# A routed expert layer after cross attention on one core: three edits where the phases meet

## The chip, the cores and the metric

One core of one Trainium2 chip runs the whole kernel. The metric is the device time of one execution in microseconds (us); the median of three runs is shown. One further execution was recorded by the hardware profiler, and all rows below are from it.

## The reference

```python
x = x + xattn(layernorm(x), ctx, Wq, Wkv, Wout, bout)      # x: (2, 1024, 256), ctx: (2, 154, 256), 16 heads, causal mask
x = x + moe(layernorm(x), Wg, W1, W2)                      # 2048 tokens, 8 experts

def layernorm(x): return (x - mean(x)) / sqrt(var(x) + 1e-5)

def moe(xt, Wg, W1, W2):
    probs = softmax(xt @ Wg)                               # (2048, 8)
    sel = for each expert, its 256 tokens of highest probability
    tok2exp = the most probable expert of those that selected the token, else argmax(probs)
    for e in range(8):
        out += where(tok2exp == e, probs[:, e], 0) * (gelu(xt @ W1[e]) @ W2[e])     # W1: 256 x 512, W2: 512 x 256
```

All inputs and the output are float32.

## The kernel before, in words

The five engines (TensorE, VectorE, ScalarE, GpSimd, and SyncE for most of the DMA) each have an instruction stream of their own, written out by hand, and wait for each other on semaphores only. The order of the work is thus the order of the lines in each engine's block.

**Attention** takes the time up to about 231 us of the span: projections, then eight groups of four heads. The change does not touch it, except for one memset in GpSimd's opening lines.

**Between the layers** (231 to 254 us) TensorE multiplies by Wout (`wout`, L1255), VectorE adds the residual (`x1_row`, L1755) and takes the statistics of each of the 16 row tiles (`stats2` L1761, `mean2` L1768). After the last `mean2`, VectorE adds EPS to all variances into `ve` (L1832), ScalarE takes the square roots into `rstd` (L925) and then loads the table of Exp with a dummy activation (L926). VectorE inverts the roots and refines them by one Newton step (L1835 to L1838), scales the logits less their maxima (L1840, `lsub_done`), and ScalarE takes their exponentials (L928). In `below_top` (L1784) VectorE subtracts the maxima of the last four tiles.

**Routing** (254 to 285 us) chooses the 256 tokens of each expert by a search over digits of the probabilities, numbers all tokens by expert, and gives them to slots: 128 slots are one expert tile, `NS_MOST` = 20 tiles are always computed, and four more only if the counts ask for them. The token of each slot comes as a sum over TensorE products in PSUM bank 3 (`slots_ready`); VectorE adds its two parts to the table `slot_tok` of 24 columns (L1942, `idx_done`), then works on until `gate_v` (L1954), whose products give the gates. TensorE fills its waits with matmuls whose result nobody reads (`keep_running`, L1309); 28 of them stand ahead of the experts (L1367).

Rows of `token_rows` in HBM are 512 wide: the normalised row (256) and the row with the residual (256). GpSimd gathers the rows of a tile by an indirect DMA (`take`, L792: 128 rows of 2 KB into `xs_sb`, a ring of six) and scatters the result into the output (`give`, L800: rows of 1 KB out of `y_sb`, a ring of four). It issues six takes first and then, for each tile, waits for the result of VectorE, issues the take six tiles ahead and the give. A token index of 2048 (a slot without a token) is out of bounds and moves nothing.

**The experts** (285 to 364 us): for tile k TensorE transposes the normalised half of the rows (`ffn_xt`, L1369), multiplies by W1 (`ffn_w1`, L1377) and, after the gelu of ScalarE, by W2 (`ffn_w2`, L1390) into bank 6 or 7. It is written two tiles deep: `ffn_w1(k+1)`, `ffn_xt(k+2)`, `ffn_w2(k)`. ScalarE copies the W1 of the tile's expert (`ffn_w`), the transposed rows (`ffn_x`) and applies the gelu (`ffn_h`). VectorE copies the W2 (`ffn_v`) and forms gate times result plus residual (`ffn_y`, L1963). The kernel ends when SyncE has seen the last give land (L672).

```python
            keep_running(28)                                # L1367
            ...
            tiles: ffn_xt(0); keep_running(6); ffn_w1(0, first two chunks); ffn_xt(1); ffn_w1(0, the rest)
                   then for each k: ffn_w1(k + 1); ffn_xt(k + 2); ffn_w2(k)
```

## Time and profile before

| | |
|---|---|
| time, median of 3 runs | 368.13 us (367.52 to 368.17) |
| the profiled execution, its own time | 368.32 us |
| its span in the profile | 366.4 us |
| TensorE busy | 351.9 us, 96% of the span |
| ScalarE, VectorE, GpSimd busy | 264.4, 206.4, 125.1 us |
| chain that ended last | 78% of it in TensorE instructions |

The span runs from the first to the last recorded instruction; the execution's own time has 1.9 us around it. Busy time of TensorE holds the filler matmuls too, so a busy share of 96% does not say that it is useful work; the chain of waits and the timeline say what each stretch stands on. In a row of a timeline the numbers are start and duration in us, then engine, line, operation, output<-input by the program's names, shape and count, and in brackets the engine's idle time before it and what ended it. PEld is TensorE's weight load, POOL is GpSimd, and a name with a q (POOLq, SPq) is the engine's own instruction queue. `mid`, `pbuf`, `v_st` and `piece_f` are large buffers which the routing and the experts reuse under other names.

### The profile page before, as it was taken

How to read it: one execution, taken by the hardware profiler on the slowest of the kernel's cores; microseconds unless marked ns; L12 is line 12 of the kernel's file. 1: busy time of each engine (PE TensorE's matmuls, PEld its weight loads, DVE VectorE, ACT ScalarE, POOL GpSimd, SP SyncE). 2: the span in 40 equal slices, each digit the busy share in tenths (PEclk: the TensorE clock that was granted, in tenths of full speed). 3: DMA queues.
4: the chain of work that ended last, by engine and by line, in shares of the span. 5: the costliest groups of instructions: out<-in, count | busy, mean ns of one | idle time of the engine just before them, and what ended most of it. 6: DMA issues, size and time to landing. Idle time of an engine off the chain costs nothing.

```text
span 366.4 us, 11141 instructions
## 1 busy us (share of the span) xinstructions
PE 351.9 (96%) x4401; PEld 225.0 (61%) x4401; DVE 206.4 (56%) x707; ACT 264.4 (72%) x386; POOL 125.1 (34%) x220
## 2 busy tenths in 40 slices
PE   8999999999999999999999999998787999999995
PEld 7757547443434444443434444588666899999994
DVE  4999787554545545463545545598779232333322
ACT  2575564999999999999999999614881545545440
POOL 6455669101001313112031303711432646555523
PEclk9999999999999999999999999999999999999999
DMA  8624789413456482755546123700660521323200
GB/s 262 189 90 127 227 259 338 137 66 104 119 188 166 119 233 34 236 133 162 147 124 170 35 41 92 239 1 3 215 215 33 153 86 57 114 69 91 71 30 32
DMA packets 37327, 47.71 MB, mean 130 GB/s; under 512 B 8764, under 2 KB 26610, under 8 KB 37265
## 3 DMA queue, kind: packets, MB, share of 16 engines
q1 hardware_dynamic: 34368, 40.26, 37.1%
q0 software_dynamic: 2560, 6.30, 5.7%
q8 instruction: 39, 0.64, 0.7%
q10 hardware_dynamic: 337, 0.32, 0.3%
q14 instruction: 23, 0.19, 0.2%
HBM read 32.71 MB, written 13.81 MB: 127 GB/s over the span
## 4 chain that ended last, share of the span: by engine, by line
PE 78%; ACT 9%; DVE 6%; issue 2%; POOL 2%; DMA 1%; POOLq 0%
PE ps L1167 20%; PE ps L1143 19%; PE ps L1384 9%; PE ps L1396 9%; PE ps L1121 8%; ACT pbuf L892 7%; PE ps L1067 4%; PE ps L1036 2%; ACT v_st L941 1%; DVE stats L1764 1%; DVE xe L1759 1%; PE ps L1373 1%; DMA mid<-token_rows,slot_tok 1%; PE ps L1260 1%; POOL pbuf L778 1%
## 5 line engine op out<-in xcount | busy, mean ns | idle before, releaser
L892 ACT ACTIVATE pbuf<-ps 128x948 f32<-128x948 f32 (+2 forms) x192 | 167.5, 1028 | 0.1
L1728 DVE SCALAR_TENSOR_TENSOR pbuf<-pbuf,seen 128x128 f32<-128x128 f32 (+1 forms) x256 | 70.9, 309 | 65.6 <-ACT pbuf L892 64.9
L1143 PE MATMUL ps<-q_st,k_st 98*32 98x512 bf16 (+4 forms) x1920 | 100.0, 328 | 1.5 <-ACT pbuf L892 1.4
L1167 PE MATMUL ps<-pbuf,v_st 128*32 128x512 f32 (+4 forms) x1024 | 96.3, 472 | 0.0
L1143 PEld LDWEIGHTS ps<-q_st,k_st 98*32 98x32 bf16 x1920 | 46.7, 96 | 68.5 <-issue 27.3
L747 POOL TENSOR_TENSOR mid<-mid 64x256 f32<-64x256 f32 x28 | 20.2, 751 | 69.1 <-DVE pbuf L1721 50.9
L1167 PEld LDWEIGHTS ps<-pbuf,v_st 128*32 128x32 f32 x1024 | 27.3, 109 | 25.4 <-issue 10.5
L1384 PEld LDWEIGHTS ps<-mid,piece_f 128*128 128x128 f32 x320 | 38.7, 192 | 1.2 <-issue 0.3
L1384 PE MATMUL ps<-mid,piece_f 128*128 128x128 f32 x320 | 39.0, 275 | 0.2 <-issue 0.2
L1396 PE MATMUL ps<-pbuf,mid 128*128 128x256 f32 x160 | 37.7, 379 | 0.0
L977 ACT ACTIVATE mid<-ps 128x512 f32<-128x512 f32 x20 | 11.9, 597 | 34.5 <-PE ps L1384 34.5
L1969 DVE SCALAR_TENSOR_TENSOR mid<-ps,slot_gate,mid 128x256 f32<-128x256 f32 x20 | 9.7, 483 | 47.7 <-PE ps L1396 47.7
L1121 PE MATMUL ps<-mid,pbuf 128*128 128x512 f32 (+1 forms) x80 | 32.3, 540 | 0.0
L795 POOL DMA_INDIRECT mid<-token_rows,slot_tok x20 | 21.6, 1079 | 27.7 <-DVE mid L1969 21.5
L1396 PEld LDWEIGHTS ps<-pbuf,mid 128*128 128x128 f32 x160 | 28.9, 190 | 3.1
L715 POOL COPY v_st<-wts 32x16 f32<-32x16 f32 x32 | 6.1, 192 | 68.9 <-PE ps L1167 67.3
L804 POOL DMA_INDIRECT out<-mid,slot_tok x20 | 20.2, 1008 | 17.2 <-DVE mid L1969 12.2
L1312 PE MATMUL ps<-same_e,ones_b 128*128 128x128 bf16 x380 | 25.1, 219 | 0.0
L967 ACT COPY piece_f<-wts 128x1024 f32 x20 | 20.9, 1046 | 3.9 <-DVE more L1951 3.5
L1312 PEld LDWEIGHTS ps<-same_e,ones_b 128*128 128x128 bf16 x380 | 21.9, 98 | 0.2
L729 POOL TENSOR_TENSOR wts<-pbuf,wts 128x512 bf16<-128x512 f32 (+1 forms) x20 | 21.3, 1067 | 1.6
L868 ACT CAST wts<-ps 128x512 bf16<-128x512 f32 (+1 forms) x20 | 10.4, 524 | 15.1 <-PE ps L1121 15.1
(268 smaller groups left out, 386.8 us busy)
## 6 DMA issues: line engine op xcount, KB each, us to landing
wts<-in_L_ffn_W SPq DMA_DIRECT2D x16, 512.0 KB, 5.3
k_st<-k_cut SPq DMA_DIRECT2D x48, 147.2 KB, 3.0
q_st<-q_cut SPq DMA_DIRECT2D x48, 128.0 KB, 3.0
q_cut<-wts SPq DMA_DIRECT2D x8, 384.0 KB, 3.8
k_cut<-wts SPq DMA_DIRECT2D x8, 384.0 KB, 4.5
token_rows<-xe SPq DMA_DIRECT2D x4, 512.0 KB, 4.1
mid<-mid SPq DMA_DIRECT2D x28, 64.0 KB, 2.4
mid<-reciprocals SPq DMA_DIRECT2D x28, 64.0 KB, 2.3
```

Of the source, the lines that this page charges most:

```text
L729: nc.gpsimd.tensor_tensor(piece[:, i % NPIECES, 2, 0:w], rem[:, i % NREM, 0:w], piece[:, i % NPIECES, 1, 0:w], ALU.subtract).then_inc(low_ ...
L747: last = nc.gpsimd.tensor_tensor(mine, mine, den[at:at + GH * HD, n0:n0 + S // SCALE_CUTS], ALU.mult)
L795: pool.indirect_dma_start(xs_sb[k % XRING], None, rows_d[:, :], bass.IndirectOffsetOnAxis(slot_tok[:, k:k + 1], 0), bounds_check=T - 1, oo ...
L892: nc.scalar.activation(pbuf[:, s % 2, r, c0:end], st_ps[(s * GH + r) % NST][:, c0:end], ACT.Exp, scale=SCALE).then_inc(exp_done, 1)
L967: nc.scalar.copy(w1c_sb[k % 2], w1_sb[:, bass.ds(e * (KT * F), KT * F)]).then_inc(fw_done, 1)
L1121: last = nc.tensor.matmul(bk[:, 0:w], w_ap, xcT[:, b, k, c0:c0 + w], start=(k == 0), stop=(k == KT - 1))
L1143: last = nc.tensor.matmul(st_ps[(s * GH + r) % NST][c:c + 32, a:z], k_st[pa][:, r, t * P + c:t * P + c + 32], q_st[pa][:, r, q0 + a - c0:q ...
L1167: last = nc.tensor.matmul(o_ps[32 * r:32 * r + 32, a:z], v_st[pa][:, t, r, :], pbuf[:, s % 2, GH - 1 if t == SHORT else r, a + dc:z + dc], ...
L1312: nc.tensor.matmul(bank(4)[:, 0:P], ones_b[:, :], same_e[:, :], start=True, stop=True)
L1384: last = nc.tensor.matmul(bank(2 + k % 2)[:, c * P:(c + 1) * P], w1c_sb[k % 2][:, kk * F + c * P:kk * F + (c + 1) * P], xT_sb[k % 2][:, kk ...
L1396: last = nc.tensor.matmul(bank(6 + k % 2)[:, 0:D], hT_sb[k % 2][:, kk * P:(kk + 1) * P], w2c_sb[k % 2][:, kk * D:(kk + 1) * D], start=(kk ...
L1728: last = nc.vector.scalar_tensor_tensor(a, a, 3.0e38, seen[:, off:off + w], ALU.min, ALU.mult)
```

## The change

1. **Roots.** `mean2` now counts on a semaphore of its own, `mean2_done`, and ScalarE takes the root straight from the variances, with EPS as the bias operand (a column `eps_c`, filled once by GpSimd at the start). VectorE meanwhile adds EPS and takes the reciprocal of the variances, and reaches the same refined value as root times reciprocal, so that its own reciprocal no longer stands behind the root.
2. **First gather.** For tile 0 there is one more indirect DMA, ahead of the six: 128 half rows (the normalised 1 KB alone) into `first_x`, which is the last buffer of `y_sb`. Its index column `first_tok` is twice the token, formed by VectorE ahead of `slot_tok`. The full rows follow in the order 1, 2, 0, 3, 4, 5, and `ffn_xt(0)` reads `first_x`. The registers of the bounds are set once ahead of all of it, `give` counts its semaphore up before its wait and not behind it, and the fillers ahead of the experts are 14 in place of 28.
3. **Last tile.** `ffn_w2` of the last tile is cut into two halves of 128 columns, in banks 6 or 7 and 4, and VectorE forms the result in two halves too, the first while TensorE works on the second.

The declarations of semaphores are left out here:

```diff
--- before.py
+++ after.py
@@ -223,6 +223,7 @@
         stats = sb("stats", [P, TT, 6])
         mv = sb("mv", [P, TT, 2])
         ve = sb("ve", [P, TT])
+        eps_c = sb("eps_c", [P, 1])
...
@@ -432,6 +438,7 @@
         xT_sb = [work(D) for _ in range(2)]
         hT_sb = [work(F) for _ in range(2)]
         y_sb = [work(D) for _ in range(RING)]
+        first_x = y_sb[RING - 1]
...
+        first_tok = sb("first_tok", [P, 1], U32)
...
+            nc.gpsimd.memset(eps_c[:, :], EPS).then_inc(eps_made, 1)
...
@@ -786,29 +795,38 @@
             nc.gpsimd.tensor_copy(r_gs[:, 1, :], r_gate).then_inc(gate_cut, 1)
             pool.wait_ge(gate_cut, 3)
             nc.gpsimd.tensor_tensor(r_gs[:, 2, :], r_gate, r_gs[:, 1, :], ALU.subtract).then_inc(gate_cut, 1)
+            pair_end = pool.to_reg(T * XW // D - 1)
+            token_end = pool.to_reg(T - 1)
+            pool.wait_ge(rows_sent, 16 * 2 * (TT // 4))
+            pool.sem_inc(index_there, 1)
+            pool.wait_ge(first_done, 1)
+            pool.indirect_dma_start(first_x, None, rows_d.rearrange("t (h d) -> (t h) d", d=D),
+                                    bass.IndirectOffsetOnAxis(first_tok[:, 0:1], 0),
+                                    bounds_check=pair_end, oob_is_err=False).then_inc(first_in, 16)
             pool.wait_ge(idx_done, 1)
-            pool.wait_ge(rows_sent, 16 * 2 * (TT // 4))
 
             def take(k):
 
                 pool.sem_inc(index_there, 1)
                 pool.indirect_dma_start(xs_sb[k % XRING], None, rows_d[:, :], bass.IndirectOffsetOnAxis(slot_tok[:, k:k + 1], 0),
-                                        bounds_check=T - 1, oob_is_err=False).then_inc(xs_in[k % XRING], 16)
+                                        bounds_check=token_end, oob_is_err=False).then_inc(xs_in[k % XRING], 16)
 
             out_rows = out.rearrange("b s d -> (b s) d")
 
             def give(k):
 
+                pool.sem_inc(index_there, 1)
+                if k in (NS_MOST - 1, NS - 1):
+                    pool.wait_ge(y_first, 1 if k == NS_MOST - 1 else 2)
                 pool.wait_ge(fy_done, k + 1 + 2)
-                pool.sem_inc(index_there, 1)
                 pool.indirect_dma_start(out_rows, bass.IndirectOffsetOnAxis(slot_tok[:, k:k + 1], 0), y_sb[k % RING], None,
-                                        bounds_check=T - 1, oob_is_err=False).then_inc(sent[k % RING], 16)
-
-            for k in range(XRING):
+                                        bounds_check=token_end, oob_is_err=False).then_inc(sent[k % RING], 16)
+
+            for k in [1, 2, 0] + list(range(3, XRING)):
                 take(k)
             for k in range(NS_MOST):
-                pool.wait_ge(fy_done, k + 1 + 2)
                 if k + XRING < NS_MOST:
+                    pool.wait_ge(fy_done, k + 1 + 2)
                     take(k + XRING)
                 give(k)
...
@@ -919,10 +937,11 @@
             take_raw(0, 1)
             take_raw(1, 0)
             nc.scalar.activation(warm[:, 1:2], ones_b[0:1, 0:1], ACT.Sqrt)
+            act.wait_ge(eps_made, 1)
             take_back(0, 1)
             take_back(1, 0)
-            act.wait_ge(ve2_done, 1)
-            nc.scalar.activation(rstd[:, :], ve[:, :], ACT.Sqrt).then_inc(sqrt2_done, 1)
+            act.wait_ge(mean2_done, TT)
+            nc.scalar.activation(rstd[:, :], mv[:, :, 1], ACT.Sqrt, bias=eps_c[:, :]).then_inc(sqrt2_done, 1)
             nc.scalar.activation(warm[:, 2:3], ones_b[0:1, 0:1], ACT.Exp)
...
@@ -1364,13 +1383,17 @@
                 last = nc.tensor.matmul(bank(5)[:, 0:3 * NS], in_tile[t // RUN][:, :, t % RUN],
                                         gate_v[:, t, :, :].rearrange("p c n -> p (c n)"), start=(t == 0), stop=(t == TT - 1))
             last.then_inc(gates_ready, 1)
-            keep_running(28)
+            keep_running(14)
 
             def ffn_xt(k):
-                pe.wait_ge(xs_in[k % XRING], 16 * (k // XRING + 1))
+                if k == 0:
+                    pe.wait_ge(first_in, 16)
+                else:
+                    pe.wait_ge(xs_in[k % XRING], 16 * (k // XRING + 1))
                 pe.wait_ge(fx_done, k + 1)
+                rows = xs_sb[k % XRING] if k else first_x
                 for kk in range(KT):
-                    last = nc.tensor.transpose(bank(k % 2)[:, kk * P:(kk + 1) * P], xs_sb[k % XRING][:, kk * P:(kk + 1) * P],
+                    last = nc.tensor.transpose(bank(k % 2)[:, kk * P:(kk + 1) * P], rows[:, kk * P:(kk + 1) * P],
                                                ident[:, :])
                 last.then_inc(fx_ready, 1)
...
-            def ffn_w2(k):
+            def ffn_w2(k, cuts=1):
 
                 pe.wait_ge(fv_done, k + 1)
                 pe.wait_ge(fg_done, k + 1 + 2)
                 pe.wait_ge(fy_done, k + 1)
-                for kk in range(FT):
-                    last = nc.tensor.matmul(bank(6 + k % 2)[:, 0:D], hT_sb[k % 2][:, kk * P:(kk + 1) * P],
-                                            w2c_sb[k % 2][:, kk * D:(kk + 1) * D], start=(kk == 0), stop=(kk == FT - 1))
-                last.then_inc(fy_ready, 1)
+                w = D // cuts
+                for a in range(0, D, w):
+                    for kk in range(FT):
+                        last = nc.tensor.matmul(bank(4 if a else 6 + k % 2)[:, 0:w], hT_sb[k % 2][:, kk * P:(kk + 1) * P],
+                                                w2c_sb[k % 2][:, kk * D + a:kk * D + a + w], start=(kk == 0), stop=(kk == FT - 1))
+                    last.then_inc(fy_ready if a + w == D else fy_first, 1)
...
-                    ffn_w2(k)
+                    ffn_w2(k, 2 if k == k1 - 1 else 1)
...
-                nc.vector.bn_aggr(mv[:, WTILES[n], :], stats[:, WTILES[n], :]).then_inc(dve_step, 1)
-                steps[0] += 1
+                nc.vector.bn_aggr(mv[:, WTILES[n], :], stats[:, WTILES[n], :]).then_inc(mean2_done, 1)
...
@@ -1828,14 +1852,19 @@
             mean2(TT - 2)
             tops(WTILES[12], WTILES[15] + 1)
             mean2(TT - 1)
-            v.wait_ge(dve_step, steps[0])
-            nc.vector.tensor_scalar_add(ve[:, :], mv[:, :, 1], EPS).then_inc(ve2_done, 1)
+            v.wait_ge(mean2_done, TT)
+            seq(nc.vector.tensor_scalar_add(ve[:, :], mv[:, :, 1], EPS))
+            count(nc.vector.reciprocal(nt1[:, :], ve[:, :]))
+            inverted = steps[0]
             below_top(WTILES[12], WTILES[15] + 1)
             v.wait_ge(sqrt2_done, 1)
-            seq(nc.vector.reciprocal(rstd[:, :], rstd[:, :]))
-            seq(nc.vector.scalar_tensor_tensor(nt1[:, :], rstd[:, :], -0.5, rstd[:, :], ALU.mult, ALU.mult))
-            seq(nc.vector.tensor_tensor(nt1[:, :], nt1[:, :], ve[:, :], ALU.mult))
-            seq(nc.vector.scalar_tensor_tensor(rstd[:, :], nt1[:, :], 1.5, rstd[:, :], ALU.add, ALU.mult))
+            v.wait_ge(dve_step, inverted)
+            count(nc.vector.scalar_tensor_tensor(ve[:, :], rstd[:, :], -0.5, rstd[:, :], ALU.mult, ALU.mult))
+            squared = steps[0]
+            count(nc.vector.tensor_tensor(shift2[:, :], rstd[:, :], nt1[:, :], ALU.mult))
+            v.wait_ge(dve_step, squared)
+            seq(nc.vector.tensor_tensor(ve[:, :], ve[:, :], nt1[:, :], ALU.mult))
+            seq(nc.vector.scalar_tensor_tensor(rstd[:, :], ve[:, :], 1.5, shift2[:, :], ALU.add, ALU.mult))
...
@@ -1938,6 +1967,8 @@
             seq(nc.vector.tensor_scalar(r_nt, r_nt, TO_TILES, 1.0 / P, ALU.subtract, ALU.mult))
             count(nc.vector.tensor_tensor_scan(r_end, r_one[:, 0:E], r_nt, 0.0, ALU.mult, ALU.add))
             v.wait_ge(slots_ready, 1)
+            nc.vector.tensor_scalar(first_tok[:, :], bank(3)[:, 0:1], bank(3)[:, NS:NS + 1], XW / D, ALU.add,
+                                    ALU.mult).then_inc(first_done, 1)
             with nc.allow_low_precision(reason="sums of two whole numbers, at most 2 * T"):
                 nc.vector.tensor_reduce(slot_tok[:, :], bank(3)[:, 0:2 * NS].rearrange("p (c n) -> p n c", c=2), AX.X,
                                         ALU.add).then_inc(idx_done, 1)
...
-            def ffn_y(k):
-
-                v.wait_ge(fy_ready, k + 1 + 2)
+            def ffn_y(k, lasts=0):
+
+                a = 0
                 v.wait_ge(xs_in[k % XRING], 16 * (k // XRING + 1))
                 if k >= RING:
                     v.wait_ge(sent[k % RING], 16 * (k // RING))
-                nc.vector.scalar_tensor_tensor(y_sb[k % RING], bank(6 + k % 2)[:, 0:D], slot_gate[:, k:k + 1],
-                                               xs_sb[k % XRING][:, D:XW], ALU.mult, ALU.add).then_inc(fy_done, 1)
+                if lasts:
+                    a = D // 2
+                    v.wait_ge(fy_first, lasts)
+                    nc.vector.scalar_tensor_tensor(y_sb[k % RING][:, 0:a], bank(6 + k % 2)[:, 0:a], slot_gate[:, k:k + 1],
+                                                   xs_sb[k % XRING][:, D:D + a], ALU.mult, ALU.add).then_inc(y_first, 1)
+                v.wait_ge(fy_ready, k + 1 + 2)
+                nc.vector.scalar_tensor_tensor(y_sb[k % RING][:, a:], bank(4 if a else 6 + k % 2)[:, 0:D - a], slot_gate[:, k:k + 1],
+                                               xs_sb[k % XRING][:, D + a:XW], ALU.mult, ALU.add).then_inc(fy_done, 1)
...
-                    ffn_y(k)
+                    ffn_y(k, 0 if k < k1 - 1 else 1 if k1 == NS_MOST else 2)
```

## Rows read from the trace of the kernel before

**Rows 1.** Chain of waits in order of time (start, us, what), roots to exponentials.

```profile
251.01 0.18 DVE ve L1832
251.22 0.22 ACT rstd L925
251.45 1.28 ACT L926
252.85 0.30 ACT v_st L928
```

**Rows 2.** Timeline of the same stretch, three of VectorE's instructions.

```profile
250.80 0.17 DVE L1771 BATCH_NORM_AGGREGATE mv<-stats 128x2 f32<-128x6 f32 x1
...
251.46 0.25 DVE L1835 RECIPROCAL rstd<-rstd 128x16 f32<-128x16 f32 x1 [0.16 <-ACT rstd L925]
...
252.38 0.38 DVE L1840 TENSOR_TENSOR v_st<-v_st,rstd 128x128 f32<-128x128 f32 x1
```

**Rows 3.** Chain of waits in order of time, from the slot table to the second tile.

```profile
281.46 0.22 DVE slot_tok L1942
...
281.81 0.03 POOLq L795
...
284.25 4.26 DMA mid<-token_rows,slot_tok
288.56 0.44 PE ps L1373 x2
```

**Rows 4.** Timeline of the stretch between routing and experts.

```profile
276.96 0.16 DVE L1920 TENSOR_SCALAR v_st<-ps 128x1 f32<-128x1 f32 x1
...
282.51 1.34 DVE L1954 TENSOR_TENSOR mid<-mid,ps 128x1152 bf16<-128x1152 bf16 x1
282.69 1.25 POOL L795 DMA_INDIRECT mid<-token_rows,slot_tok  x1 [4.65 <-issue]
...
284.25 1.00 POOL L795 DMA_INDIRECT mid<-token_rows,slot_tok  x1 [0.31 <-issue]
284.47 1.73 PE L1312 MATMUL ps<-same_e,ones_b 128*128 128x128 bf16 x28
...
286.43 0.41 PE L1373 MATMUL ps<-ident,mid 128*128 128x128 f32 x2 [0.23 <-issue]
...
287.35 1.13 PE L1384 MATMUL ps<-mid,piece_f 128*128 128x128 f32 x8 [0.17 <-issue]
```

**Rows 5.** Landing after issue, us: the fifth take alone (L795), then the last three gives (L804).

```profile
DMA to landing us min/median/max: 3.3/3.3/3.3
DMA to landing us min/median/max: 2.1/2.1/2.1
```

**Rows 6.** DMA queues from 285.9 to 286.0 us: packets, MB, share of 16 engines.

```profile
q8 instruction: 1, 0.02, 62.9%
```

**Rows 7.** Timeline, two instructions of tiles 0 and 3 that need gathered rows.

```profile
293.67 0.48 DVE L1969 SCALAR_TENSOR_TENSOR mid<-ps,slot_gate,mid 128x256 f32<-128x256 f32 x1 [6.10 <-PE ps L1396]
295.14 0.25 PEld L1373 LDWEIGHTS ps<-ident,mid 128*128 128x128 f32 x2
```

**Rows 8.** Timeline of the tail.

```profile
362.01 0.98 POOL L804 DMA_INDIRECT out<-mid,slot_tok  x1 [2.54 <-DVE mid L1969]
362.34 0.48 DVE L1969 SCALAR_TENSOR_TENSOR mid<-ps,slot_gate,mid 128x256 f32<-128x256 f32 x1 [1.24 <-PE ps L1396]
363.73 0.98 POOL L804 DMA_INDIRECT out<-mid,slot_tok  x1 [0.75 <-issue]
```

**Rows 9.** Chain of waits in order of time, the last W1 and the last two W2.

```profile
357.06 1.78 PE ps L1384 x16
358.85 1.74 PE ps L1396 x8
...
361.24 0.03 POOLq L804
361.27 0.74 issue
```

**Rows 10.** Timeline, a VectorE instruction of 128x128 that reads PSUM.

```profile
277.73 0.29 DVE L1925 TENSOR_TENSOR pbuf<-ps,pbuf 128x128 f32<-128x128 f32 x1
```

**Rows 11.** SyncE's waits from 270 us on (waited for: us in total, times, longest).

```profile
SPq L672 <- DMA out<-mid,slot_tok: 82.5, 2, 81.0
```

**Rows 12.** The stretch 364.5 to 365 us: busy us by engine, TensorE's granted clock, DMA.

```profile
364.50:365.00 0.50, 0.00 (x0) 0.00 (x0) 0.00 (x0) 0.00 (x0) 0.21 (x1) 0.92 0.00 0
```

More of the change, by code:

```diff
@@ L271, in xattn_ffn @@
         dve_step = sem("dve_step")
+        eps_made = sem("eps_made")
         ve_done = sem("ve_done")
@@ L318, in xattn_ffn @@
         refined = sem("refined")
-        ve2_done = sem("ve2_done")
+        mean2_done = sem("mean2_done")
         sqrt2_done = sem("sqrt2_done")
@@ L358, in xattn_ffn @@
         index_there = sem("index_there")
+        first_done = sem("first_done")
+        first_in = sem("first_in")
         fx_ready = sem("fx_ready")
@@ L364, in xattn_ffn @@
         fv_done = sem("fv_done")
+        fy_first = sem("fy_first")
+        y_first = sem("y_first")
         fy_ready = sem("fy_ready")
```

## The prediction

> **What bounds it now.** I read the chain of waits in order of time first. From 288.56 us to the end it is TensorE's matmuls back to back, one tile after another, and the change leaves that stretch as it is. So each edit can only move when that run of matmuls begins, or shorten what stands behind it. The chain has three places that the edits touch. The first is the root: add, root, table load, exponential [rows 1]. The second is the head of the experts: slot table, GpSimd's queue, one gather of 4.26 us, and the transposes of the **second** tile [rows 3]. It is the second take that ends last there, not the one the change halves. The third is the tail: last VectorE instruction, last scatter, SyncE's wait for it [rows 8, 11]. The timeline then gives the instructions beside the chain, and the DMA views the landings.
>
> **Root.** Before, VectorE's last mean ends at 250.97 [rows 2], the add takes 251.01 to 251.18, the root starts at 251.22 and the Exp table 0.23 later [rows 1]. With the root on the means it starts where the add starts, 251.01, so root, table load and exponential come 0.21 to 0.22 earlier: the exponential at 252.63. VectorE has to have the scaled logits by then. Its new line from 251.01: add 0.18, reciprocal 0.25 [rows 2], three short steps at 0.17 to 0.18 with some 0.03 between all of them, scaling 0.38 [rows 2], together 1.50 and so 252.51 in place of 252.76. The subtraction of the last maxima starts before the reciprocal has left and costs at most 0.1. ScalarE thus ends last, by 0.1 or less. Bounds: 0.1 if VectorE's added waits show, 0.25 if both gain alike. I take **0.22**. All of routing stands on this chain, so it all comes earlier by this; the rows in HBM that the takes read are written by then, since ahead of the first take the chain shows the slot table and no DMA [rows 3]. The times below are in the clock of the trace before, without this shift.
>
> **Head, the first gather.** VectorE gets one instruction of 128x1 from PSUM, 0.16 us [rows 4]. It ends at about 281.62; the slot table and all behind it on VectorE (tile numbers, gate products) come about 0.07 later, since consecutive independent instructions overlap. GpSimd no longer waits for the 24 columns, and the counter and the register move are no longer between the wait and the DMA. From the register move to the start of the DMA instruction it took 0.85 at the first take (281.84 to 282.69) [rows 3, 4] and 0.74 at a give [rows 9], so the new gather starts at 282.38 to 282.5; I take 282.45, which is 0.24 earlier. Its instruction should again take longer than 1.00: the first took 1.25 and lay wholly beside VectorE's 1.34 us of gate products, the second 1.00 [rows 4]. This the trace shows as durations only; the Trainium skill, GPSIMD Engine Reference, Key points, gives it a cause: GpSimd and VectorE share SBUF interfaces, and VectorE instructions with two SBUF inputs or in a two-port mode contend. I take 1.2, ending at 283.65.
>
> When does it land? A full take lands 3.3 us after its start where nothing disturbs it, a give of half the bytes 2.1, the last three alike [rows 5]. The first take, with 0.25 of delay in its instruction, must have landed by 286.43, where its transposes begin [rows 4], so within 3.7. The half gather lies between 2.1 + 0.2 and 3.7, that is between 284.75 and 286.15. A read from HBM is more like a take than like a give, with less to move: I take 3.1, 285.55.
>
> TensorE: the 28 fillers take 1.73 [rows 4], so 14 take 0.86 away, and VectorE's 0.07 comes back. They end at 285.41 in place of 286.20; the transposes follow by some 0.15, at 285.6, hence 0.8 earlier. Filler, copy and the first half of W1 follow as before (287.35 plus 1.13 is 288.48 [rows 4]) and end at 287.65. Without the earlier landing, the shorter filler would be worth nothing.
>
> **Head, the second gather.** It decides. Its instruction starts 0.31 behind the end of the first [rows 4]: 283.95, in place of 284.25. It now lands after 4.26, while the fifth takes 3.3 [rows 3, 5]. Something held it: at 285.9, while it is in flight, one packet of the instruction queue (program code) takes 0.629 x 16 x 0.1 = 1.0 us of one of the 16 DMA engines that share the gather [rows 6], and the full first gather is ahead of it on the same engines. If it lands after 3.3 to 3.6 it is there at 287.25 to 287.55, before TensorE asks at 287.65; the gain is then TensorE's, **0.80**. If it again takes 4.26, it is there at 288.2 and the gain is 0.30. I take the first: half the bytes are ahead of it, and where the packet of code falls beside it is open.
>
> The rest of the order is covered. The full rows of tile 0 are fourth now: three more starts at 1.3 to 1.65 after 283.95 put them at about 286.7, landed by 290.3; VectorE wants them at 293.67 less the gain [rows 7]. Tile 3's rows start near 288.3 and land by 291.9, TensorE wants them at 295.14 less the gain [rows 7]. Slack is 2.3 us or more, so the extra DMA of 1.3 us on GpSimd costs nothing; without the six deep ring it would cost its 1.3. VectorE's copies and ScalarE's copies of weights start after the slot table as before, 0.07 later, and are ahead of their use by over a microsecond.
>
> **Tail.** Eight passes at 256 columns take 1.74, sixteen at 128 columns 1.78 [rows 9]: TensorE ends 0.04 later. VectorE's last instruction has 128 columns: 0.29 to 0.31 [rows 10] for 0.48, while the first half runs beside TensorE: 0.17 earlier. Net 0.13. Behind VectorE's end at 362.82 the give starts at 363.73 [rows 8], 0.91, of which 0.74 are behind the register move [rows 9]. The counter is moved ahead of the wait and the register is set long before: 0.07 to 0.14 less; a second wait is added, which has long been met. I take 0.13. The previous give's instruction ends at 362.99 less the same [rows 8], so it does not hold it. The scatter then lands 2.1 later as before [rows 5] and SyncE ends the kernel [rows 11]. Tail: **0.26**, bounds 0.1 and 0.35.
>
> **Sum.** 0.22 + 0.80 + 0.26 = 1.28. The profiled execution took 368.32; less 1.28 is 367.04. The median of the runs is 0.19 below that execution, so 368.13 - 1.28 = **366.85**.
>
> The Trainium skill, DMA: Bandwidth & Descriptors, Anatomy of one DMA, speaks against the half row: by its fit, about 2.0 us plus bytes over 436 GB/s, cutting 256 KB to 128 KB saves only 0.30 us. No row here has a gather of half size; by that rule it would be rival B below.
>
> **Rivals.**
> - **A**, the forecast: TensorE's own line sets the start of the second tile. 366.85. Chance 0.42.
> - **B**, size hardly matters: the half gather lands 3.4 to 3.6 after its start, near 285.95. The transposes are 0.45 earlier, not 0.8, and the second tile follows: 0.22 + 0.45 + 0.26 = 0.93, 367.2. For it: what surrounds the bytes dominates in the give, 2.1 for 128 KB [rows 5]. Against it: a take with twice the bytes takes 1.2 longer than a give. Chance 0.13.
> - **C**, the second gather lands late again, 4.26 after 283.95: 0.22 + 0.30 + 0.26 = 0.78, 367.35. For it: the row itself [rows 3], and that a packet of code may meet this gather again [rows 6]. Chance 0.33.
> - **D**, slower: with half the fillers gone TensorE idles for the gather and its granted clock falls from 2.4 to 1.2 GHz, as behind its last matmul, where the mean over 364.5 to 365.0 is 0.92, so that the fall lies in it [rows 12]. The first matmuls of the experts then take twice their time; 2.7 us of them (the 24 that follow the second transposes) cost 2.7, less the 1.28: 369.5. [...] Chance 0.04.
> - **E**, the head gains nothing: the added DMA pushes the second gather to 284.25 or later, or the new waits eat it. Root and tail alone: 367.65. For it: one more instruction of 1.0 to 1.3 us stands ahead of the second take, and the start of the first gained only 0.24. Chance 0.08.
>
> **How the numbers follow.** About 0.2%, 0.74 us, is what a measurement can tell here; that is 367.39. A and B are below it, C lies on it and goes half each way, E is above it, D slower. Faster by more: 0.42 + 0.13 + a bit over a third of C = 0.66; within: 0.30; slower: 0.04. The range takes A with all upper bounds (0.25 + 0.9 + 0.35 = 1.5, and 0.3 for the spread of runs: 366.3) up to E with its spread, 367.8; D lies outside.
>
> **What would show it.** The exponential starts 0.2 closer to the last mean, with the table load right behind the root. GpSimd's first DMA starts 0.8 to 0.9 after the first index column. The first transposes follow the 14 fillers by under 0.3 us (A), or wait for the DMA (B). The second tile's transposes wait for nothing (A) or stand in the chain behind a DMA of over 4 us (C). The tail from the last W2 matmul to the end is 0.3 shorter. Wrong would be: a granted clock under 1.0 between 284 and 292, or a tile that waits for its rows later on.

## The result, and the profile of the changed kernel

The changed kernel takes **366.63 us** (median of 21 runs, 365.85 to 367.39); the kernel before takes 367.55 in the runs beside it. The ratio is 0.9973 with a 95% interval of 0.9966 to 0.9979: 0.99 us faster, between 0.77 and 1.25. The forecast was 366.85, 1.28 less than before.

The profiled execution took 366.27 us, 2.05 less than that of before. That is not the change alone: the mean ahead of the root starts at 250.16, at 250.80 before [rows 2], and ahead of it only one memset and the semaphore that the means count on were edited. Over the profiles of this study that instruction starts anywhere from 249.93 to 251.20. So I compare stretches from a common event, first of all from the start of that mean.

The page, its first lines and its chain:

```profile
span 364.3 us, 11100 instructions
...
PEclk9999999999999999999999999999999999999999
...
PE 80%; ACT 9%; DVE 7%; issue 2%; POOL 1%; POOLq 0%; ACTq 0%
```

The granted clock is at its full digit in all forty slices: rival D did not happen.

Timeline of the roots (start, us busy, engine and line; in brackets idle time and what ended it), to be held against [rows 1, 2]:

```profile
250.16 0.17 DVE L1796 BATCH_NORM_AGGREGATE mv<-stats 128x2 f32<-128x6 f32 x1
250.37 0.17 DVE L1856 TENSOR_SCALAR ve<-mv 128x16 f32<-128x16 f32 x1
250.37 0.31 ACT L944 ACTIVATE rstd<-mv,eps_c 128x16 f32<-128x16 f32 x1 [9.42 <-DVE mv L1796]
250.58 0.25 DVE L1857 RECIPROCAL nt<-ve 128x16 f32<-128x16 f32 x1
250.70 1.28 ACT L945 ACT_TABLE_LOAD   x1
251.56 0.38 DVE L1869 TENSOR_TENSOR v_st<-v_st,rstd 128x128 f32<-128x128 f32 x1
```

Root and add start together, as the diff has it. But the root takes 0.31 where it took 0.22 [rows 1], so the exponential (252.10 in the chain) starts 1.94 behind the mean's start; before it was 252.85 less 250.80, 2.05. The gain is 0.11, half of the 0.22 forecast. VectorE's scaling ends at 251.94, ahead of ScalarE, as argued.

Further on that is lost. This is VectorE at the first compare of the second half of the search, in the changed kernel:

```profile
265.01 0.16 DVE L1909 TENSOR_SCALAR_CACHE_REDUCE ndig<-ps 128x3 f32<-128x3 f32 x1 [0.29 <-PE ps L1344]
265.46 0.34 DVE L1897 TENSOR_SCALAR_CACHE_REDUCE v_st<-pbuf,cand 128x128 bf16<-128x128 f32 x1 [0.28 <-DVE ndig L1909]
```

and in the kernel before, whose second line has no idle time in brackets:

```profile
265.75 0.16 DVE L1880 TENSOR_SCALAR_CACHE_REDUCE ndig<-ps 128x3 f32<-128x3 f32 x1 [0.29 <-PE ps L1325]
265.96 0.34 DVE L1868 TENSOR_SCALAR_CACHE_REDUCE v_st<-pbuf,cand 128x128 bf16<-128x128 f32 x1
```

From the start of one line to that of the next it is 0.45 now and was 0.21. Beside it lies a packet of program code. The DMA queues from 265.46 to 265.56 us in the changed kernel, and from 266.24 to 266.34 us in the kernel before:

```profile
q8 instruction: 1, 0.02, 66.4%
...
q8 instruction: 1, 0.02, 62.2%
```

In all nine profiles with the root part this packet of 16 KB starts 0.01 to 0.06 behind the start of the held compare. In all five without it, it starts 0.26 to 0.34 behind that compare, which is about where the next one starts; there the two compares stand 0.33 to 0.34 apart, and 0.27 in the others. So VectorE loses time where the packet lies in both, and with the root part one compare earlier and by more: from `ndig` to the second compare it is 0.72 in place of 0.54. No run moves the packet alone, so that it is the cause is argued from this coincidence and not shown.

Exponential to first index column takes 28.80 in place of 28.61; mean to index column 30.74 in place of 30.66. The root part gains nothing by the time the slot table is made.

Timeline of the head, against [rows 4]:

```profile
280.90 0.22 DVE L1970 TENSOR_SCALAR first_tok<-ps 128x1 uint32<-128x1 f32 x1
281.04 0.20 DVE L1973 TENSOR_REDUCE slot_tok<-ps 128x24 uint32<-128x48 f32 x1
281.42 1.25 POOL L803 DMA_INDIRECT mid<-token_rows,first_tok  x1 [3.95 <-DVE slot_tok L1973]
282.07 1.34 DVE L1985 TENSOR_TENSOR mid<-mid,ps 128x1152 bf16<-128x1152 bf16 x1
282.97 1.00 POOL L811 DMA_INDIRECT mid<-token_rows,slot_tok  x1 [0.31 <-issue]
284.03 0.95 PE L1331 MATMUL ps<-same_e,ones_b 128*128 128x128 bf16 x14
284.81 0.39 PE L1396 MATMUL ps<-ident,mid 128*128 128x128 f32 x2
285.71 1.13 PE L1407 MATMUL ps<-mid,piece_f 128*128 128x128 f32 x8 [0.17 <-issue]
286.68 0.38 PE L1396 MATMUL ps<-ident,mid 128*128 128x128 f32 x2
```

The releaser named for the gather, `slot_tok`, ends at 281.24; the wait in the code is for `first_tok`, the line above it, which ends at 281.12. The gather starts 0.30 behind that, where I had put 0.74 to 0.85. The chain of waits in order of time shows what remains:

```profile
283.47 0.72 PE ps L1383 x16
284.20 0.78 PE ps L1331 x14
284.98 0.23 PE ps L1396 x2
...
285.71 1.13 PE ps L1407 x8
286.84 0.22 PE ps L1396 x2
```

No DMA is in it; before, the second gather was, with 4.26 [rows 3]. (The ends of matmuls are modelled in the profile, so the chain cuts the fillers off at 284.98 where the timeline has the next transposes begin at 284.81.) By their semaphores the gathers landed at 284.45 (3.03 after the start) and 286.43 (3.46), which is 0.36 and 0.25 ahead of their transposes.

Timeline of the tail, against [rows 8]:

```profile
358.77 0.48 DVE L2006 SCALAR_TENSOR_TENSOR mid<-ps,slot_gate,mid 128x256 f32<-128x256 f32 x1 [2.03 <-PE ps L1421]
...
359.66 0.35 DVE L2003 SCALAR_TENSOR_TENSOR mid<-ps,slot_gate,mid 128x128 f32<-128x128 f32 x1 [0.41 <-PE ps L1421]
360.46 0.35 DVE L2006 SCALAR_TENSOR_TENSOR mid<-ps,slot_gate,mid 128x128 f32<-128x128 f32 x1 [0.45 <-PE ps L1421]
361.60 0.98 POOL L822 DMA_INDIRECT out<-mid,slot_tok  x1 [1.08 <-DVE mid L2006]
```

In the kernel before, the last result but one is this row:

```profile
360.62 0.48 DVE L1969 SCALAR_TENSOR_TENSOR mid<-ps,slot_gate,mid 128x256 f32<-128x256 f32 x1 [2.06 <-PE ps L1396]
```

A half takes 0.35 for 0.48, and the give starts 0.79 behind VectorE's end for 0.91. From the start of the last result but one to that of the last give it is 2.83; before it was 3.11, so 0.28 is gained. The give lands 2.1 after its start, as before [rows 5].

### The profile page after: what moved, and what is told of

Same layout as the page of the kernel before. It is cut to its first block, busy times and chain, and to the rows that moved or that the text cites. A ratio compares the mean times of both kernels' runs of the same rounds, so it can differ in the third digit from the quotient of the medians.

```text
span 364.3 us, 11100 instructions
## 1 busy us (share of the span) xinstructions
PE 350.1 (96%) x4395; PEld 223.9 (61%) x4395; DVE 206.0 (57%) x710; ACT 264.5 (73%) x386; POOL 126.0 (35%) x222
## 4 chain that ended last, share of the span: by engine, by line
PE 80%; ACT 9%; DVE 7%; issue 2%; POOL 1%; POOLq 0%; ACTq 0%
PE ps L1186 20%; PE ps L1162 19%; PE ps L1407 10%; PE ps L1421 10%; PE ps L1140 8%; ACT pbuf L910 7%; PE ps L1086 4%; PE ps L1055 1%; DVE stats L1789 1%; ACT v_st L960 1%; DVE xe L1784 1%; PE ps L1396 1%; PE ps L1279 1%; POOL pbuf L787 1%; PE ps L1069 1%
## 5 line engine op out<-in xcount | busy, mean ns | idle before, releaser
L1753 DVE SCALAR_TENSOR_TENSOR pbuf<-pbuf,seen 128x128 f32<-128x128 f32 (+1 forms) x256 | 69.5, 303 | 66.9 <-ACT pbuf L910 66.4
L1421 PE MATMUL ps<-pbuf,mid 128*128 128x256 f32 (+1 forms) x168 | 37.7, 369 | 0.0
L2006 DVE SCALAR_TENSOR_TENSOR mid<-ps,slot_gate,mid 128x256 f32<-128x256 f32 (+1 forms) x20 | 9.5, 477 | 45.0 <-PE ps L1421 45.0
L1331 PE MATMUL ps<-same_e,ones_b 128*128 128x128 bf16 x366 | 24.3, 219 | 0.0
L1331 PEld LDWEIGHTS ps<-same_e,ones_b 128*128 128x128 bf16 x366 | 21.1, 98 | 0.2
```

What stands on the lines that cost most here:

```text
L1331: nc.tensor.matmul(bank(4)[:, 0:P], ones_b[:, :], same_e[:, :], start=True, stop=True)
L1421: last = nc.tensor.matmul(bank(4 if a else 6 + k % 2)[:, 0:w], hT_sb[k % 2][:, kk * P:(kk + 1) * P], w2c_sb[k % 2][:, kk * D + a:kk * D + ...
L1753: last = nc.vector.scalar_tensor_tensor(a, a, 3.0e38, seen[:, off:off + w], ALU.min, ALU.mult)
```

## The experiments

All ratios are to the kernel before, with the 95% interval.

### The parts alone

**roots_alone** makes the root part alone:

```diff
-            act.wait_ge(ve2_done, 1)
-            nc.scalar.activation(rstd[:, :], ve[:, :], ACT.Sqrt).then_inc(sqrt2_done, 1)
+            act.wait_ge(mean2_done, TT)
+            nc.scalar.activation(rstd[:, :], mv[:, :, 1], ACT.Sqrt, bias=eps_c[:, :]).then_inc(sqrt2_done, 1)
```

> The roots alone, all else as before. Theory: the profile of the changed kernel puts the exponential 1.94 us behind the start of the last mean in place of 2.05, because the root with a bias column and a strided input takes 0.31 in place of 0.22; so this part is worth 0.1 us, ratio 0.9997, and the profile shows the same 0.31 and 1.94. Rival (the prediction's size): 0.22 us, ratio 0.9994, with the 0.31 being a matter of one execution.

Measured 0.9998 (0.9989 to 1.0008): nothing. Its timeline shows the same two prices, the root of 0.31 and the compare held by 0.28:

```profile
251.12 0.31 ACT L929 ACTIVATE rstd<-mv,eps_c 128x16 f32<-128x16 f32 x1 [9.42 <-DVE mv L1775]
...
266.22 0.35 DVE L1876 TENSOR_SCALAR_CACHE_REDUCE v_st<-pbuf,cand 128x128 bf16<-128x128 f32 x1 [0.28 <-DVE ndig L1888]
```

The 28.80 from exponential to index column stands in every profile with the root part, and 28.61 in every one without it, within 0.02. So the part brings the stall, and with it the packet of code lies one compare earlier, as said above.

**head_alone** makes the early half-row gather and the 14 fillers. With it goes the order of counter and wait in `give`, which acts at the tail:

```diff
+            pool.wait_ge(first_done, 1)
+            pool.indirect_dma_start(first_x, None, rows_d.rearrange("t (h d) -> (t h) d", d=D),
...
             def give(k):
 
+                pool.sem_inc(index_there, 1)
                 pool.wait_ge(fy_done, k + 1 + 2)
-                pool.sem_inc(index_there, 1)
...
-            keep_running(28)
+            keep_running(14)
```

> First gather, order of takes, registers and 14 fillers alone; roots and tail as before. Theory: the head holds nearly all of the gain. The two profiles differ there by 1.3 us, of which about 0.25 was a packet of code beside the second gather of the one execution profiled before; so 0.9 to 1.1 us, ratio 0.9970 to 0.9976, and the first gather starts 0.30 us behind its index column. Rival: the parts cover each other and the head alone gives 0.5 or less, ratio 0.9986 or more.

Measured 0.9971 (0.9959 to 0.9982), 1.07 us: as much as the whole change, within the error.

```profile
281.39 1.25 POOL L798 DMA_INDIRECT mid<-token_rows,first_tok  x1 [3.95 <-DVE slot_tok L1959]
...
286.65 0.38 PE L1388 MATMUL ps<-ident,mid 128*128 128x128 f32 x2
```

The gather again starts 0.30 behind the index column (end 281.09). Mean to second transposes takes 36.44, against 37.76 before. At the tail, where the last tile is not cut, the give starts 0.28 behind VectorE's end at 360.86, against 0.91 before:

```profile
360.38 0.48 DVE L1986 SCALAR_TENSOR_TENSOR mid<-ps,slot_gate,mid 128x256 f32<-128x256 f32 x1 [1.24 <-PE ps L1411]
361.14 0.98 POOL L815 DMA_INDIRECT out<-mid,slot_tok  x1 [0.74 <-DVE mid L1986]
```

The counter ahead of the wait is thus worth 0.63 at the give's start, if no second wait is added. Of that 0.25 is lost again, as this give lands after 2.37 in place of 2.12 (more on this at one_wait).

**tail_alone** cuts the last tile's W2 in two:

```diff
-                    ffn_w2(k)
+                    ffn_w2(k, 2 if k == k1 - 1 else 1)
```

> The last tile in two halves alone; the give keeps its counter between wait and DMA as before and gets a second wait ahead of it. Theory: VectorE ends 0.13 earlier and the give starts as late behind it as before (0.91) or later, so 0.1 us, ratio 0.9997. Rival: 0.26 as predicted, ratio 0.9993, if the order of counter and wait has no part in it.

Measured 0.9995 (0.9984 to 1.0006). The prediction had 0.26 us for the tail, and 0.18 has an error of 0.4; the profile alone tells a size. The give starts at 363.67, 0.97 behind VectorE's end at 362.70: here the counter is behind the wait, as before, and the second wait is added.

```profile
363.67 0.98 POOL L808 DMA_INDIRECT out<-mid,slot_tok  x1 [0.64 <-issue]
```

The three gains sum to 0.07 + 1.07 + 0.18 = 1.32, each good to about 0.4; the whole measured 0.99. They are not pure parts: the counter's move is in head_alone, and the second wait is in tail_alone.

### The head taken apart

**fillers_14** is the kernel before with 14 fillers (`keep_running(14)`), nothing else.

> The kernel before with 14 fillers in place of 28 ahead of the experts, nothing else. Theory (the prediction's sentence): worth nothing, within 0.1 us, since the gathers of the kernel before land when the long filler ends (the first transposes at 286.43 stood 0.23 behind the fillers, the second at 288.56 behind a gather). Rival: 0.3 to 0.5 us faster, if in most executions the second gather is not held and lands near 287.7.

Measured 0.9999 (0.9988 to 1.001). TensorE is early and waits 1.00 for the first gather:

```profile
285.69 0.41 PE L1373 MATMUL ps<-ident,mid 128*128 128x128 f32 x2 [1.00 <-issue]
```

The second transposes stand 37.50 behind the mean for 37.76. The second gather landed 3.6 after its start for 4.26, with the whole first gather still ahead of it as before; no 16 KB packet of code lay beside it here (the view of line 795 at 283.5 us):

```profile
DMA to landing us min/median/max: 3.6/3.6/3.6
```

**head_28** is the head part with the 28 fillers left in.

> The head's part alone, but with the 28 fillers of before. Theory: the early gathers are worth next to nothing without the shorter filler, as the shorter filler was without them: TensorE reaches the first transposes 0.86 us later than with 14, no gather is waited for, and of the 1.3 us (profile) of the head alone 0.4 to 0.5 stay; ratio 0.9988, and 0.8 us slower than head_alone. Rival: the half gather carries the gain and the fillers are a detail; ratio 0.9975 or less.

Measured 0.9999 (0.9989 to 1.0009), about 1.0 us slower than head_alone (by the two ratios, good to 0.6). The rows have landed and TensorE is still at its fillers:

```profile
284.04 1.73 PE L1323 MATMUL ps<-same_e,ones_b 128*128 128x128 bf16 x28
285.61 0.39 PE L1388 MATMUL ps<-ident,mid 128*128 128x128 f32 x2
```

Timed, neither half of the head part gains by itself, each good to 0.4, and together they gain 1.07. The profiles say something less sharp. Of the 1.32 by which the second transposes come earlier, head_28 has 0.56 (37.20 behind the mean): the waits for the two gathers are gone. Shortening the filler brings the other 0.76 on top of that, and without the early gathers only the 0.26 of fillers_14. So the shorter filler needs the earlier gathers; that the earlier gathers are worth nothing alone is what the timed runs say and the profile does not.

**through_counter** puts the counter's instruction between the wait and the first gather:

```diff
-            pool.sem_inc(index_there, 1)
             pool.wait_ge(first_done, 1)
+            pool.sem_inc(index_there, 1)
```

> The changed kernel with one swap: the counter of GpSimd's queue comes behind the wait for the first index column and ahead of the first gather, as in the kernel before, so that the wait sits on the counter and not on the DMA. Theory: an indirect DMA that carries the wait itself starts 0.30 us behind the signal, one with another queue instruction between starts 0.7 to 0.85 behind it; all gathers come 0.4 to 0.5 later, the second one sets the transposes of tile 1, and this costs 0.15 to 0.3 us against the changed kernel, ratio to before 0.9979. Rival: the 0.30 comes from something else (registers set early), it stays 0.30 to 0.4 and nothing is lost.

```profile
282.45 1.25 POOL L803 DMA_INDIRECT mid<-token_rows,first_tok  x1 [4.58 <-DVE slot_tok L1973]
...
285.62 0.41 PE L1396 MATMUL ps<-ident,mid 128*128 128x128 f32 x2 [0.23 <-issue]
```

The column ends at 281.52 here, so the gather starts 0.93 behind it, and the transposes wait. Mean to second transposes takes 37.02 against 36.52. The order of two instructions on GpSimd's queue is worth 0.5 us at the second transposes in the profile; the timed ratio, 0.9978 (0.9968 to 0.9988), cannot be told from the changed kernel's.

**whole_rows** gathers 2 KB rows in the first gather (256 KB for 128 KB):

```diff
-        first_x = y_sb[RING - 1]
+        first_x = mid[:, work_at[0] - 2 * D:work_at[0]]
...
-            pool.indirect_dma_start(first_x, None, rows_d.rearrange("t (h d) -> (t h) d", d=D),
+            pool.indirect_dma_start(first_x, None, rows_d[:, :],
```

> The changed kernel, but its first gather takes whole rows (256 KB in place of 128 KB) into a buffer of that size. Theory: it lands 0.5 to 0.6 us later (3.5 to 3.65 after its start in place of 3.03) and pushes the second gather's data back by as much, so that the second tile's transposes wait: 0.3 to 0.5 us lost against the changed kernel, ratio to before 0.9983. Rival (size hardly matters, rival B of the prediction): 0.30 later at most, which the fillers hide, and nothing is lost.

It landed 3.52 after its start for 3.03, and the second transposes come at 36.74 for 36.52. The second gather, now behind 256 KB as in the kernel before, landed after 3.51: the bytes ahead of it were not what held it there. Timed: 0.9974 (0.996 to 0.9988), nothing lost that can be measured. The half row is worth 0.49 of landing, of which the profile shows 0.22 on the path. The Trainium skill, DMA: Bandwidth & Descriptors, Anatomy of one DMA, gives 0.30 for these bytes by its fit; the two landings here differ by more, and the measurement decides.

**root_without_bias** leaves EPS out under the root (VectorE's line still has it):

```diff
-            nc.scalar.activation(rstd[:, :], mv[:, :, 1], ACT.Sqrt, bias=eps_c[:, :]).then_inc(sqrt2_done, 1)
+            nc.scalar.activation(rstd[:, :], mv[:, :, 1], ACT.Sqrt).then_inc(sqrt2_done, 1)
```

> The changed kernel with the roots taken of the variances alone; EPS is left out under the root (the reciprocal beside it keeps it). Theory: the root takes 0.31 in place of 0.22 because of its bias column, an operand more to read; here it takes 0.22 again. Rival: it is the input with a stride of two (the variances lie between the means); then it stays at 0.31.

```profile
250.90 0.22 ACT L944 ACTIVATE rstd<-mv 128x16 f32<-128x16 f32 x1 [9.42 <-DVE mv L1796]
```

It takes 0.22 again: the bias column costs the 0.09, and the exponential stands 1.84 behind the mean, the 0.21 earlier that the prediction had. The stall in the search stays, so it does not hang on the bias. This kernel ran once, in the profile, so it has no timed ratio.

### The tail, and the spread

**one_wait** lets both halves count on one semaphore, so that the DMA carries its only wait:

```diff
-                if k in (NS_MOST - 1, NS - 1):
-                    pool.wait_ge(y_first, 1 if k == NS_MOST - 1 else 2)
-                pool.wait_ge(fy_done, k + 1 + 2)
+                pool.wait_ge(fy_done, formed(k))
```

> The changed kernel with one wait ahead of the last give in place of two: both halves of the last result count on the semaphore that the give waits for. Theory: in the profile of the changed kernel every give but the last starts 0.28 us behind the end of VectorE's result, the last 0.79, as its second wait is an instruction of its own ahead of the DMA; with one wait it also starts 0.28 to 0.30 behind, so 0.5 us faster than the changed kernel, ratio to before 0.996. Rival: the last give is late for another reason (its predecessor, the load behind it), it stays at 0.75 to 0.8 and the time is that of the changed kernel, 0.9973.

```profile
361.19 0.98 POOL L823 DMA_INDIRECT out<-mid,slot_tok  x1 [0.57 <-DVE mid L2007]
```

The give starts 0.28 behind VectorE's end at 360.91, 0.5 sooner than in the changed kernel, as expected. Yet the ratio is 0.9984 (0.9973 to 0.9996), no better. The give landed after 3.0 in place of 2.1. The DMA queues over the first 2.1 us behind its start (361.2 to 363.3 us; the last line is the give itself, with its time to landing):

```profile
q8 instruction: 1, 0.02, 2.6%
q14 instruction: 1, 0.01, 1.8%
...
out<-mid,slot_tok POOLq DMA_INDIRECT x1, 3.0
```

Two packets of program code lie beside it: 0.026 x 16 x 2.1 = 0.9 us and 0.018 x 16 x 2.1 = 0.6 us of one engine each. In the changed kernel's profile from 361.5 on there is one small one and no q8:

```profile
q14 instruction: 1, 0.01, 1.2%
...
out<-mid,slot_tok POOLq DMA_INDIRECT x1, 2.1
```

To see whether that is this kernel's or one execution's, both were run again.

> The changed kernel once more, beside the next two on the same chip. Both theories: ratio to before 0.9966 to 0.9979, as measured first; the profile shows the second tile's transposes 36.5 us behind the start of the last mean, as the first one did (36.52), and the last give 0.79 behind VectorE. What may differ is where the packets of program code fall beside the last give and so when it lands: 2.1 us after its start if none meets it.

> The kernel with one wait ahead of the last give, once more. Theory: the give starts 0.28 behind VectorE again; in the first execution profiled it landed 3.0 after its start in place of 2.1, as two packets of program code (876 and 589 ns) began between its start and its landing. If that is tied to the program (the code is fetched at a place in the instructions), it recurs, the 0.5 is lost again, and the ratio is 0.998 as before. Rival: it was a matter of one execution; then it lands after 2.1 to 2.3 and the ratio is 0.996, 0.5 us faster than changed_again.

**changed_again**: 0.9975 (0.9962 to 0.9987), give 0.79 behind VectorE, landing 2.1. **one_wait_again**: 0.9961 (0.9948 to 0.9975), give 0.28 behind, landing 2.5. Half a microsecond is gained at the start and most of it lost in the landing; the timed runs do not tell the two kernels apart. The landing of the last give was 2.1 in the kernel before, roots_alone, tail_alone, fillers_14, whole_rows and both profiles of the changed kernel; 2.4 to 3.0 in head_alone, head_28, through_counter, root_without_bias and all with one wait. Root_without_bias has the two packets in 0.2 us beside its give (362.6 to 362.8):

```profile
q8 instruction: 1, 0.02, 28.5%
q14 instruction: 1, 0.01, 11.0%
```

The traces divide these landings cleanly. In all fourteen, one packet of 8 KB (q14) starts 1.3 to 1.6 behind VectorE's end, so its place goes with the program. A give that starts 0.79 to 0.97 behind VectorE has it 0.40 to 0.70 into itself and lands after 2.1. One that starts at 0.28 has it 1.02 to 1.20 into itself and lands after 2.4 to 2.5. A packet of 16 KB (q8) falls beside the give in three profiles only (through_counter, root_without_bias, one_wait), which landed after 2.7 to 3.0; one_wait_again has none. So 0.25 to 0.43 of the half microsecond is lost in each of these four early gives, and more than all of it in one_wait, where the 16 KB packet comes on top.

**one_wait_8_fillers** cuts the fillers further, from 14 to 8.

> One wait ahead of the last give and 8 fillers in place of 14 ahead of the experts. Theory: in the changed kernel the first gather lands 0.36 ahead of the first transposes and the second 0.25 ahead of its own, so 6 fillers less (0.37 us) bring 0.2 to 0.3 at the second tile (36.25 to 36.3 behind the last mean), until the second gather is what is waited for. Rival: the gathers are waited for at once and nothing is gained there (36.5).

Measured 0.9978 (0.9964 to 0.9992). Mean to second transposes 36.28, 0.24 sooner than with 14, and no gain that can be measured. No version beats the changed kernel by more than the error.

## Why the prediction was right, and where its terms were not

Sign and total held: 0.77 to 1.25 us measured, 1.28 forecast, a little above the interval. It held in part by luck: its terms erred both ways. In the profiles, from the mean's start to the end, the change gains 115.63 less 114.14, 1.49: root -0.08, head 1.32, tail 0.28, and -0.03 of rounding and what lies between.

- **Root, 0.22.** A mis-sized term. "With the root on the means it starts where the add starts" holds, and the table load follows. But the step took the root at its old 0.22 and missed that its new bias column costs 0.09 (root_without_bias). "All of routing stands on this chain, so it all comes earlier by this" failed outright: 0.19 is lost in the search, where a packet of program code now lies beside an earlier compare. Timed alone the part gives 0.07 with an error of 0.37.
- **Head, the start of the first gather.** "The new gather starts at 282.38 to 282.5", 0.74 to 0.85 behind the signal: 0.30 (head_alone, and the changed kernel). I had carried over the price of takes and gives that have a counter or another wait between wait and DMA. through_counter puts it back: 0.93. The landing, 3.03 after the start, was forecast as 3.1. VectorE beside it, as the cause of the 1.25 of GpSimd's instruction, is not borne out: in the kernel before the instruction lay beside VectorE's gate products, in the changed kernel only 0.60 of it does, and it takes 1.25 all the same.
- **Head, TensorE's line, 0.80.** 1.32 in the profiles, 1.07 timed. I treated the first transposes as following the fillers in both kernels. They do in the changed one, where they even start 0.17 ahead of the modelled end of the last filler (284.81 against 284.98). Before, they stood 0.23 behind it [rows 4]; the gather, not the filler, was what ended last, by 0.40 (its last recorded count is at 286.34). Of the 1.24 from the mean to the second transposes, 0.98 is there at the first: 14 fillers (1.73 less 0.95 = 0.78) plus 0.40, less 0.20 by which the fillers start later behind the mean (0.08 from the root part, 0.12 from the added instruction of VectorE, forecast as 0.07). Fillers_14 shows it from the other side: with 14 fillers gone it is the gather that TensorE waits for.
- **Head, the second gather.** "If it lands after 3.3 to 3.6 it is there": 3.46, from an earlier start. The remaining 0.26 of the 1.24 comes here. The forecast gave two reasons for the 4.26: the packet of code and the full first gather ahead. The second is out, by fillers_14 (3.6) and whole_rows (3.51), where 256 KB are ahead as before. For the first all profiles speak: thirteen gathers have a 16 KB packet start 1.4 to 2.1 behind their own start, and they land after 3.9 to 4.9; of the 70 others that can be read up to 293 us, all but one (5.45) land after 3.2 to 3.8. Nothing moved the packet alone. Rival C did not happen, and that is luck in part: the packet starts 35.0 to 35.1 behind the mean in the three profiles with the old head and 28 fillers, and 35.8 to 38.8 in those with the new head. It meets a later gather there, whose tile is not yet wanted. The gather comes 0.64 earlier behind the mean by the edit; that the packet comes later was not foreseen, and why it does is open.
- **"Without the earlier landing, the shorter filler would be worth nothing":** confirmed by the timed runs (fillers_14).
- **Rival B** did not happen: the half gather lands after 3.03, not 3.4 to 3.6. But with a landing of 3.52 (whole_rows) only 0.22 is lost, and not the 0.35 between A and B.
- **Tail, 0.26.** 0.28 in the profile, by luck. From the second transposes to VectorE's last end it is 74.13 in place of 74.26, the net 0.13 forecast, though the halves take 0.35 where I took 0.29 to 0.31 from a tensor product [rows 10]. The give's 0.79 behind VectorE is the 0.78 forecast, but out of two errors. "0.07 to 0.14 less" for the counter was 0.63 (head_alone), and "a second wait is added, which has long been met", put at nothing, took 0.51 back (0.28 again in one_wait). So the third edit as built does not pay: against head_alone VectorE ends 0.08 earlier and the give starts 0.51 later behind it. In the profiles the time from the second transposes to the end is 77.6 for head_alone's 77.4; the timed runs cannot tell the two kernels apart.
- **Rival D, slower:** the granted clock was 1.00 from 284 to 292 us, the upper level, TensorE being busy 7.83 of these 8 us.

Two things are open. What holds VectorE for 0.28 at one compare is not shown; the same instructions surround it in both kernels, and what it waits for had been met. The packet of code beside it is the candidate that the traces offer. And the profiles say more than the timed runs: 1.49 for 0.99 in the change, and from the mean to the end 0.89 for 0.04 in head_28. Late landings of the last give in some executions, beside packets of code, would account for 0.3 to 0.9 in those, but timed runs have no trace, so how often it happens is not shown.

## What to carry to other kernels

Where a DMA on GpSimd's queue is awaited, let it carry its one wait itself: keep counters and register moves ahead of the wait, and do without a second wait, even one that has long been met: it cost 0.51 here. Before a stretch of filler is cut, ask what lands at its end, and make the landing earlier in the same edit; the shorter filler alone was worth nothing here. Compare two profiles from a common event behind the part that was not edited: here 0.64 of 2.05 us arose ahead of it.

## What was unexpected of the hardware

- An indirect DMA starts 0.28 to 0.31 us behind the signal when it carries the wait, 0.79 to 1.03 when a counter, a register or a second wait stands between.
- GpSimd's part of the first gather takes 1.25 in every kernel, of half rows or whole, whether all of it lies beside VectorE's gate products (before) or 0.60 of it (changed). The next takes 1.00, with 0.44 beside them in the changed kernel. So the overlap alone does not set it; what does is open.
- Packets of program code go with late landings: the last scatter took 2.4 to 2.5 in place of 2.1 with one of 8 KB starting 1.0 to 1.2 behind its start, 2.7 to 3.0 with one of 16 KB besides, and gathers took 3.9 to 4.9 in place of 3.2 to 3.8 with one of 16 KB starting 1.4 to 2.1 behind theirs.
- A column as bias makes an activation of 128x16 take 0.31 in place of 0.22.
- VectorE stood idle for 0.28 ahead of one compare in every kernel with the root part, over ten microseconds behind the edited lines, and each time a 16 KB packet of code started within 0.06 of that compare's start.
